# Starting each expert stage on tiles planned from three quarters of the tokens, with the last quarter routed between their instructions

**Profiler page.** One profiled execution on the slowest core, in us unless ns is written; L12 is line 12 of the kernel. 1 busy time (PEld: TensorE's weight loads), 2 busy tenths in 40 slices (PEclk: granted clock), 3 DMA queues, 4 the chain that ended last, 5 costly groups with the idle time before them and its releaser, 6 DMA issues.

```text
span 2190.3 us, 65445 instructions
## 1 busy us (share of the span) xinstructions
PE 1833.0 (84%) x25822; PEld 1465.7 (67%) x25822; DVE 1559.8 (71%) x5079; ACT 1108.5 (51%) x2201; POOL 1266.2 (58%) x1338
## 2 busy tenths in 40 slices
PE   4875772199999949999999999999999935999997
PEld 2764551177777747887777777777777623777776
DVE  6685465077787756888978797878878663777775
ACT  2432210177777745555544544444444214777775
POOL 3346517457876744455465555656555663777776
PEclk9775565599999969999989999898989756999999
DMA  9210002255655561000000000000000004555564
GB/s 150 80 60 24 25 10 85 96 182 181 188 188 185 187 130 23 3 3 3 3 10 10 10 10 11 10 10 9 11 10 10 12 29 146 190 185 191 184 195 134
DMA packets 95413, 174.31 MB, mean 80 GB/s; under 512 B 53256, under 2 KB 66550, under 8 KB 95108
## 3 DMA queue, kind: packets, MB, share of 16 engines
q10 hardware_dynamic: 21312, 102.00, 14.3%
q1 hardware_dynamic: 56516, 41.86, 8.4%
q0 software_dynamic: 17280, 26.26, 3.6%
HBM read 134.71 MB, written 36.72 MB: 78 GB/s over the span
## 4 chain that ended last, share of the span: by engine, by line
PE 41%; DVE 12%; issue 6%; ACT 3%; POOL 1%; DMA 1%; DVEq 0%; POOLq 0%; ACTq 0%; SPq 0%; another core or an unknown queue 0%
PE ps L1179 8%; PE ps L1098 5%; PE ps L1099 5%; PE ps L1100 5%; PE ps L1214 4%; PE ps L1228 4%; PE ps L1250 2%; PE ps L1225 2%; PE ps L1233 2%; PE ps L1182 1%; PE ps L1138 1%; ACT rounded L891 1%; DVE arena L1375 1%; PE ps L1240 1%; PE ps L1211 1%
## 5 line engine op out<-in xcount | busy, mean ns | idle before, releaser
L1098 PE MATMUL ps<-rounded 97*128 97x512 f32 (+4 forms) x952 | 386.9, 406 | 12.9 <-DMA rounded<-weights_by_expert 4.8
L1099 PE MATMUL ps<-rounded 97*128 97x512 f32 (+4 forms) x952 | 370.6, 389 | 0.0
L1100 PE MATMUL ps<-rounded 97*128 97x512 f32 (+4 forms) x952 | 370.4, 389 | 0.0
L1179 PE MATMUL ps<-rounded 128*128 128x224 f32 (+1 forms) x2256 | 365.3, 305 | 1.7 <-DVE arena L1300 1.7
L870 ACT ACTIVATE rounded<-ps 128x512 fp32r<-128x512 f32 (+1 forms) x444 | 259.6, 585 | 168.1 <-PE ps L1100 133.8
L1179 PEld LDWEIGHTS ps<-rounded 128*128 128x128 f32 x2256 | 317.9, 206 | 39.7 <-issue 12.1
L1930 DVE TENSOR_TENSOR rounded<-arena,rounded 128x512 fp32r<-128x512 f32 (+1 forms) x296 | 215.4, 729 | 138.3 <-ACT arena L871 109.7
L634 POOL TENSOR_TENSOR rounded<-arena,rounded 128x512 fp32r<-128x512 f32 (+1 forms) x148 | 186.2, 1258 | 168.3 <-ACT arena L871 162.5
L871 ACT ACTIVATE arena<-ps 128x512 f32<-128x512 f32 (+1 forms) x444 | 260.0, 586 | 0.0
L700 POOL TENSOR_TENSOR w<-arena,consts 128x384 f32<-128x384 f32 x128 | 107.4, 839 | 226.4 <-DVE arena L1384 226.4
L1098 PEld LDWEIGHTS ps<-rounded 97*128 97x128 f32 (+2 forms) x952 | 167.4, 176 | 64.6 <-issue 15.8
(11 more groups left out here) (334 smaller groups left out, 3862.1 us busy)
## 6 DMA issues: line engine op xcount, KB each, us to landing
rounded<-weights_by_expert ACTq DMA_DIRECT2D x148, 673.0 KB
arena<-rows SPq DMA_DIRECT2D x68, 208.0 KB
residual<-in_x SPq DMA_DIRECT2D x16, 384.0 KB, 7.1
weights_by_expert<-rounded SPq DMA_DIRECT2D x8, 672.0 KB, 3.8
residual<-after_ffn SPq DMA_DIRECT2D x12, 384.0 KB, 6.5
w<-in_w SPq DMA_DIRECT2D x4, 576.0 KB
rows<-arena SPq DMA_DIRECT2D x11, 208.0 KB
after_ffn<-arena POOLq DMA_INDIRECT x142
```

The lines of the kernel that those rows point to most:

```text
L1098: pe.matmul(dst, left[0], right[0], start=start, stop=False)
L1099: pe.matmul(dst, left[1], right[0], start=False, stop=False)
L1100: return pe.matmul(dst, left[0], right[1], start=False, stop=stop)
L1179: pe.matmul(dst[:, 0:w], x3[:, x_part, n, slot, tokens], wtap[:, w_part, n, y + 1, 0:w], start=(y == 0 and n == x_part == w_part == 0), st ...
```

**Starting point.**

| what | us |
|---|---|
| median of the timed runs | 2173.29 |
| the profiled execution | 2192.27 |
| its span, first to last instruction | 2190.3 |
| PE busy in it | 1833.0 (84%) |
| DVE, POOL, ACT busy | 1559.8, 1266.2, 1108.5 |

**Computes.**

```python
x = x + conv0(norm(x))   # mixing along rows and columns by input-dependent softmax weights
x = x + moe0(norm(x))
x = x + conv1(norm(x))   # 3x3 convolution, a gated state-space scan, an output projection
x = x + moe1(norm(x))

def moe(x):                                    # 96 -> 384 -> 96, four experts, two per token
    probs  = softmax(x @ gate_w + gate_b)
    masked = probs * (one_hot sum of the top 2 of probs)
    masked = masked / (sum(masked) + 1e-9)
    h = gelu(x @ w1[e] + b1[e])                # exact gelu, for each expert e
    return sum over e of masked[e] * (h @ w2[e] + b2[e])
```

**Modification.** Both expert stages now begin with EARLY = 18 full tiles that are planned from three quarters of the tokens. 18 such tiles exist whatever the data: 12,288 tokens in six pairs leave at most 511 each outside full tiles, and (12,288 - 6 x 511) / 512 = 18.01. The other 16 full tiles and the three half tiles are planned when the last quarter has been placed.

- DVE: `planned` is split into `planned_early` and `planned_late` (four pieces). In layer 0 both stand ahead of the expert tiles, the early one ahead of `gated(3)` and `placed(3)`. In layer 1 `planned_early` works on the counts without the last two units; the last unit is routed by pieces of `route_unit` that stand ahead of the first rows of tile 0 and in tiles 0 and 1, and `planned_late` stands in tiles 2 to 5 at step 1.
- POOL: of the last quarter's 32 scatters, seven stand ahead of the expert tiles, three in each of the steps 2 and 5 of tiles 0 and 1, and one in step 5 of each of the tiles 2 to 14. They count on a semaphore of their own, `r_late`.
- SP: the five fixed pads are issued at once, the six others in tiles 7 to 12 (`list_pad`). Tile 0 waits for the early plan and three quarters of the scatters; tile 18 waits for the pads and `r_late`.
- ACT and PE: in layer 1 the last unit's exponential stands behind the first four weight loads, and its rank matmuls behind step 1 of tile 0.
- TAIL becomes 16. In layer 0, `fold` moves from tiles 10 to 18 to tiles 20 to 28, the gates of mixer 1 from 20 to 23 to 30 to 33, the load of its parameters from tile 4 to tile 13. `slot` is kept through the expert stage.

The diff, cut to its core:

```diff
+EARLY = 18
+FIRST_PAD = 7
+LAST_UNIT = UNITS - 1
+LATE_UNITS = SIDE // UNIT
-HEAD, TAIL = 3 * Q, 44
+HEAD, TAIL = 3 * Q, 16
...
@@ SP @@
+                    if t == EARLY:
+                        sp_.wait_ge(pads_out, 16 * (NPAIR * (l + 1) + FILL))
+                        sp_.wait_ge(r_late, 16 * SIDE * (l + 1))
...
+                    if FIRST_PAD <= t < FIRST_PAD + NPAIR:
+                        if t == FIRST_PAD:
+                            sp_.wait_ge(rt["plan"], 2 * l + 2)
+                            sp_.wait_ge(pads_set, l + 1)
+                        list_pad(l, t - FIRST_PAD)
-                    if l == 0 and t == 4:
+                    if l == 0 and t == FIRST_PAD + NPAIR:
                         mixer_weights()
...
-            pads(0)
+            fill_pads()
+            sp_.wait_ge(rt["plan"], 1)
+            sp_.wait_ge(r_out[0], 16 * SIDE * 2)
+            sp_.wait_ge(r_out[1], 16 * SIDE)
             expert_tiles(0)
...
@@ POOL @@
+            def late_rows(l, t, c):
+                if t < 2:
+                    first = 7 + 6 * t + (3 if c == ON_POOL[1] else 0)
+                    late_scatter(l, range(first, first + 3))
+                elif t < 15 and c == ON_POOL[1]:
+                    late_scatter(l, range(17 + t, 18 + t))
...
                     if c in ON_POOL:
+                        late_rows(l, t, c)
+                    if c in ON_POOL:
                         scatter(t - 2, range(0, 2) if c == ON_POOL[0] else range(2, Q))
...
-            for g in range(G):
-                cut = (22, 22, 16, SIDE)[g]
+            for g in range(G - 1):
+                cut = (22, 22, 16)[g]
...
+            pool.wait_ge(rt["slots"], G)
+            late_scatter(0, range(7))
             expert_tiles(0)
...
             steps_of_rows(step)
+            for n in range(UNIT // Q):
+                powers_of(LAST_UNIT, n)
+            late_scatter(1, range(7))
             expert_tiles(1)
...
@@ ACT @@
-                act.wait_ge(rt["plan"], l + 1)
+                act.wait_ge(rt["plan"], 2 * l + 1)
                 for t in range(2):
                     for e in range(2):
                         weights(t, e)
+                if l == 1:
+                    act.wait_ge(rt["dist"], G + UNITS)
+                    act.activation(of_unit["ge"], of_unit["gd"], ACT.Exp).then_inc(rt["exp"], 1)
                 columns(0)
...
@@ PE @@
+                    if l == 1 and step == 1:
+                        pe.wait_ge(rt["chosen"], G + UNITS)
+                        pe.wait_ge(rt["rank_read"], LAST_UNIT)
+                        first = 3 * Q * NH
+                        ranked(...)
...
@@ DVE @@
+            planned_early(carry, rc0)
             gated(G - 1)
             placed(G - 1)
-            planned(carry, rc0)
+            for n in range(4):
+                planned_late(carry, rc0, n)
...
+                def late_route(t, c):
+                    if (t, c) in ((0, 1), (0, 3), (0, 4), (1, 0), (1, 1)):
+                        last_unit(7 + ((0, 1), (0, 3), (0, 4), (1, 0), (1, 1)).index((t, c)))
+                    elif 2 <= t < 6 and c == 1:
+                        planned_late(carry1, rc, t - 2)
...
+                if l == 1:
+                    last_unit(4)
                 normal_rows(0)
+                if l == 1:
+                    last_unit(5)
                 columns(0)
                 normal_rows(1)
+                if l == 1:
+                    last_unit(6)
...
-            planned(carry1, rc)
-            expert_tiles(1)
+            planned_early(carry_before, rc)
+            expert_tiles(1, route_unit)
```

More of the change, by code:

```diff
@@ L506, in _, with fill_pads, list_pad @@
             split_weights(1)
[L508 to L520, removed]
+            def fill_pads():
+                sp_.wait_ge(pads_set, 1)
+                for k in range(FILL):
+                    at_row = NPAIR * REGION + k * T512
+                    sp_.dma_start(rows[at_row:at_row + T512, :].rearrange("(p q) n -> p q n", q=Q), pad_rows[0]).then_inc(pads_out, 16)
+            def list_pad(l, p):
+                n = sp_.value_load(counts[0:1, p:p + 1], min_val=0, max_val=TOK)
+                sp_.dma_start(rows[bass.ds(n + p * REGION, T512), :].rearrange("(p q) n -> p q n", q=Q), pad_rows[l]).then_inc(pads_out, 16)
             def expert_tiles(l):
@@ L577, in _ @@
                     sp_.wait_ge(x_first[part_ - 1], 64)
-            pads(1)
+            sp_.wait_ge(rt["plan"], 3)
+            sp_.wait_ge(r_out[0], 16 * SIDE * 4)
+            sp_.wait_ge(r_out[1], 16 * SIDE * 2)
             expert_tiles(1)
@@ L612, in scatter_group, with late_scatter @@
                     pool.indirect_dma_start(rows, bass.IndirectOffsetOnAxis(ap=slot[:, g, h:h + 1], axis=0), held_rows[:, g, h, :], None).then_inc(r_out[g % 2], 16)
+            def late_scatter(l, rows_):
+                for h in rows_:
+                    if l == 0:
+                        at, mine = slot[:, G - 1, h:h + 1], held_rows[:, G - 1, h, :]
+                    else:
+                        u, n = UNITS - LATE_UNITS + h // UNIT, h % UNIT
+                        at, mine = of_unit["slot"][:, u, n:n + 1], rows_of_unit(u)[:, n, :]
+                        if n == 0:
+                            pool.wait_ge(rt["slots"], G + u + 1)
+                            pool.wait_ge(rt["gates"], u + 1)
+                    pool.indirect_dma_start(rows, bass.IndirectOffsetOnAxis(ap=at, axis=0), mine, None).then_inc(r_late, 16)
+            def late_rows(l, t, c):
[4 more added lines that the diff above has]
+                    late_scatter(l, range(17 + t, 18 + t))
             def expert_tiles(l):
@@ L856, in expert_tiles @@
                     if (due := half_tile(step, LAG + 2)) is not None:
+                        if due == (EARLY - 2, 0):
+                            act.wait_ge(rt["plan"], 2 * l + 2)
                         weights(due[0] + 2, due[1])
@@ L1136, in y_rows @@
                     need(pe, f["comb"], l * 2 * TILES + 2 * t + e - 1)
+                    if l == 1 and t == 0:
+                        pe.wait_ge(rt["rank_read"], UNITS)
                     for i in range(blocks(t)):
@@ L1637, in mixer1 @@
             dve.wait_ge(s["o_add"], G * NQ)
+            for half in range(2):
+                route_unit(LAST_UNIT, 0, half)
+            return route_unit
         @block.vector
@@ new lines, in places @@
+            def places(rc, first, last):
+                n = last - first
+                ch.link(dve.tensor_tensor(past[:, 0:n, :], rc["j"][:, 0:n].unsqueeze(2).to_broadcast([P, n, NPAIR]),
+                                          upto_tile.unsqueeze(1).to_broadcast([P, n, NPAIR]), ALU.is_ge))
+                for k, by in enumerate((jump, rc["step_a"], rc["step_b"])):
+                    ch.link(dve.tensor_tensor(picked_[:, 0:n, :], past[:, 0:n, :], by.unsqueeze(1).to_broadcast([P, n, NPAIR]), ALU.mult))
+                    ch.link(dve.tensor_reduce(plan_f[:, k, first:last], picked_[:, 0:n, :], AX.X, ALU.add))
+                ch.done(dve.tensor_tensor(plan_f[:, 0, first:last], plan_f[:, 0, first:last], rc["j512"][:, 0:n], ALU.add))
+                ch.link(dve.tensor_scalar(plan_f[:, 2, first:last], plan_f[:, 2, first:last], 1.0, None, ALU.add))
```

101 lines of the change are left out of this document (63 added, 38 removed).

**Forecast.** PE was taken to bound the expert stages, with time to win in the holes ahead of them. 43.6 + 40.2 - 2 - 0.5 - 2 = about 79 us, less 4: 2173.3 - 75 = 2098 us; 8 in 10 range 2086 to 2126.

**Outcome.** Change in run time: -2.7%.

The changed kernel takes 2106.4 us (median of 10 runs, 2097.9 to 2111.3); the kernel before had 2177.2 beside it (median of 10). The ratio to the kernel before is 0.973 (95% interval 0.968 to 0.978); in two later comparisons on other chips it was 0.967 (0.964 to 0.971) and 0.972 (0.968 to 0.977). The ratios compare fast runs alone, so the first is not the quotient of the two medians. 75 us and 2098 were predicted, so the time was met and the gain put 4 to 17 us too high.

The account below looks back on a forecast made before the run.

Parts of the forecast that it names:

- First hole: Ahead of expert stage 0: tile 0 waits for scatter group 2 instead of 3, rows at 382.8 instead of 426.4, 43.6 us gained.
- Second hole: Ahead of expert stage 1: early plan directly follows the last unit's sums, rows at 1789.5 instead of 1830.9, 41.4 us gained.
- the ranks in tile 0: PE's rank matmuls in step 1 of tile 0, where nothing hides them: about 1.2 us lost, second hole net 40.2.
- The tiles: Work moved into both stages' tiles: 1 us a stage for POOL's lateness, 0.5 for late plan, 1 a stage for SP's loads.
- The rule that was weighed: POOL cannot write DMA descriptors during DVE's two-port operations: 50 moved scatters would cost 125 us more of POOL's time.
- The late plan in tiles: Layer 1's four pieces, 6.9 us and a little, against DVE's 2.4 us free in a tile: 0.5 us lost.
- From the profiled execution to the runs: If slow DMA issue belongs to profiling, waits behind last scatters are shorter when timed: up to 8 us less gain, half taken.
- the starved issue: Rival 1, start of each stage: SP's first loads take 5 to 8 us each, 24 us less gain, 2122; chance 0.18.
- POOL as a mild bound: Rival 2: five scatters and two subtractions exceed a tile by 0.7 us, 2122 in all; chance 0.08.
- A hard bound: Rival 3, tiles 2 to 14: scatters lengthen beside DVE to 1.86 us, 4.2 us more a tile, 2207; chance 0.05.
- the signs named: Right: PE above 19.3 of 20 us, stages at most 3 longer, POOL idle 0.5; wrong: PE or ACT waiting over 10 for POOL.

Follow-up runs that it names:

- e7: Changed kernel with layer 1's last unit, whole plan and all 32 late scatters back ahead of stage 1: 2137.3 us, ratio 0.980 to the kernel before.
- e2: The changed kernel again, no edit: 2110.1 us, ratio 0.967 to the kernel before.
- e4: Changed kernel with layer 0's late plan moved from ahead of its tiles into its tiles 2 to 5: 2133.2 us (one execution).
- e10: The changed kernel again, no edit, a third trace: 2106.6 us, ratio 0.972 to the kernel before.
- e8: The kernel before the change again, no edit, for a second trace: 2156.8 us.

**Why the prediction was right, and where it was not.**

The time (2098 against 2106) and the sign were right, and so were the two terms that make the gain.

- **First hole, right.** 43.6 us predicted, 43.6 measured by the means; the single traces give 40 to 49, so agreement to the tenth is luck. Behind group 2's last scatter SP's load starts after 3.9 us (3.6 for landing and issue) and the rows follow 1.7 later (2.6). ACT's four weight issues took 3.6 us, not 14, and were out by 357.3. The early plan was hidden behind POOL's powers, as said. (It has 19 instructions; the old plan has 29 in its 6.9 us, not 40-odd. The 4.6 us were right all the same: 4.5 in the second hole.)
- **Second hole, right.** 41.4 predicted, 42.3 measured. For the ranks in tile 0 1.2 us were put; the way from tile 0's rows to its sums is 2.9 longer. How much of that is PE's ranks and DVE's pieces is not shown, as the clock stays at 0.50 for 11.6 to 13.5 us behind these rows, where it was 9.0 to 9.5 before and in e7.
- **The tiles: this step failed.** "One more scatter (0.97 + 0.30) fits into that, with 0.5 us left", hence 1 us a stage for POOL's lateness and 4.5 us for all that was put into the tiles. Measured: 12.3 us in stage 1 and 5.2 in stage 0 (means). Three things are wrong in it. The 1.77 us of the earlier trace rows lie ahead of step 5, while the scatter stands behind it and ahead of step 2, which had none. A scatter right behind a subtraction takes 1.26 us, not 0.97. And the price of lateness was read from a fold tile, in which PE lost 0.7 us once; here a late subtraction blocks one of DVE's that PE and ACT wait for, tile after tile. The trace of before held the warning: two of L1930's 296 rows took 2.08 and 2.25 us, both under a subtraction of POOL.
- **The rule that was weighed** was held against the scatters, for which the trace agreed only in single rows. The lock between two operations, which the same section of the Trainium skill (SBUF — State Buffer, "SBUF: two separate sides") states, was left out. What decided the tiles, by the 93 rows that end 0.54 to 0.57 us behind POOL's, was of that kind.
- **The late plan in tiles**, 0.5 us: the fourth piece alone makes its tile 1.5 us longer (11.7 in e2 and e4), and 2 us after and in e10 (12.2), where the clock then fell to 0.50 (after, from 1792.1 to 1795.5 us).
- **The end**, not in the sum: 3.8 to 4.7 us more.
- **From the profiled execution to the runs**, minus 4 us: the reason given does not hold. The long waits belong to the kernel: e8's execution of 2156.8 us, faster than the median of the timed runs, has the same holes (83 and 87, 54 and 54). What separates the two is the mixers, and 4 us of the forecast rest on nothing that the runs show.

Of the rivals, the starved issue (2122) is there at a smaller size: tile 1's rows are 1 to 4.5 us later than before, and tile 0's come 5.5 and 8.2 us behind the last scatter and the last unit's sums, about as said. POOL as a mild bound is what stage 0's fast rhythm is: POOL without idle time and ACT waiting up to 2.0 us for it, at 9.57 us a tile, so 0.07 us each and not 0.7. A hard bound did not come: scatters took 1.55 us at most in the steady tiles shown. Of the signs named, three said "wrong" truly: PE fell under 19.3 of 20 us in stage 1 (19.1 at full clock), that stage is 19 us longer from tile 0's rows to the end, not 3, and POOL's idle ahead of step 5 is 0.85 us in the tiles of 10.2 us and none in those of 9.57, not 0.5. One misled: ACT waited 18.9 us for POOL in stage 0 from 401 to 490 us, and PE lost nothing there.

**What to carry to other kernels.**

Where spare time of an engine is to take up new work, look on which side of the next deadline it lies: 1.77 us ahead of step 5 were of no use to a scatter behind step 5. Look as well at what the engine that becomes late runs beside: two operations that cannot overlap turn lateness into a stall, and the tiles can settle in a slow rhythm that outlasts its cause, as in e4. And cut both traces at the same landmarks before a difference of spans is put down to a change: here 26 of 87 us were not its doing, and the granted clock differed with them.

**What the runs showed of the hardware.**

A subtraction of POOL holds one of DVE up until 0.54 to 0.57 us behind its own end (0.69 us alone, 1.69 to 2.49 under an overlap of 1 us and more); indirect scatters of POOL do not.

The end, from the last sums on, is some 4 us longer wherever late rows stand among stage 1's tiles (14.1 to 15.1 us in nine traces, 10.4 to 10.7 in the three without). The last scatter and the span after, then in e7:

```profile
core 0 of [0], span 2103.6 us
...
2094.75 0.98 POOL L660 DMA_INDIRECT out<-arena  x1 [0.30 <-issue]
```
```profile
core 0 of [0], span 2138.4 us
...
2133.37 0.98 POOL L663 DMA_INDIRECT out<-arena  x1 [0.30 <-issue]
```

From the last scatter's end it is 7.9 us after and 4.1 in e7 (4.1 before too). POOL's last drain takes 9.4 us in the first and 5.6 in the others, with the same number of scatters in all. The cause was not tried and stays open.
